# Making the rotated keys of the second attention in the first stage and loading them from HBM

### What does this kernel compute?

```python
# layer 1: attention over ctx, then 32 experts, top 8
x = x + tanh(g_xattn[0]) * L0_xattn(layernorm(x), ctx_512, ...)
x = x + tanh(g_ffn[0]) * L0_ffn(layernorm(x), ...)
# layer 2: attention over the same ctx with 16 heads
kv_r = apply_rope(kv_c, sin_k, cos_k)               # rotated context, [4, 512, 128]
k_r = einsum('bld,hdr->bhlr', kv_r, W_kr)           # keys: 16 heads of 64
scores = einsum('bhsr,bhlr->bhsl', q_r, k_r)
attn = softmax(scores, axis=-1)
ctx_c = einsum('bhsl,bld->bhsd', attn, kv_r)
...
# layer 2: 16 experts, top 2, and a shared one
```

### What was edited?

The context is loaded into the first stage and turned there by GpSimd, a sequence at a time. TensorE transposes it, and makes the keys of two heads in one bank (eight pairs for each sequence, three products a pair); ScalarE copies them, and they are stored to HBM, as is the turned context. The rotation leaves `add_and_transpose`. In the second attention a step loads its keys from HBM, both copies, one step ahead into one of two buffers, and the turned context comes from HBM at its start. The weights of a head are 896 columns instead of 1024.

```diff
@@ first_layer_attention, SyncE
+                sp.dma_start(cos2[:], cos2_in).then_inc(tabs2_s, 16)
+                sp.dma_start(sin2[:], sin2_in).then_inc(tabs2_s, 16)
+                sp.dma_start(ctx2[:], ctx2_in.rearrange("(n p) c -> p n c", p=P)).then_inc(ctx2_s, 16)
+                sp.dma_start(wkr[:], wkr_in).then_inc(wkr_s, 16)
...
+                    if b == 0:
+                        sp.wait_ge(turned_r, B)
+                        sp.dma_start(kv2_out, ctx2[:]).then_inc(sent2, 16)
+                    sp.wait_ge(kr2k_r, H // 2 * (b + 1))
+                    sp.dma_start(kr2_out[:, :, b, :].rearrange("i r s -> r i s"), kr2[:]).then_inc(sent2, 16)
@@ ScalarE
+                def split_keys(b):
+                    act.wait_ge(kt2_r, b + 1)
+                    act.activation(kvT2_hi[:], tr[1][:], ACT.Copy).then_inc(kh2_r, 1)
+
+                def keep_keys(b, some):
+                    for i in some:
+                        if b > 0 and i == 0:
+                            act.wait_ge(sent2, 16 * (b + 1))
+                        act.wait_ge(kr2_r, H // 2 * b + i + 1)
+                        act.activation(kr2[:, i, :], tr[i % 2][:], ACT.Copy).then_inc(kr2k_r, 1)
...
                 act.wait_ge(nb1_r, 2)
+                act.wait_ge(wkr_s, 16)
+                act.activation(wkr_hi[:], wkr[:], ACT.Copy).then_inc(wkh_r, 1)
...
                     if more:
                         normal_sim(b + 1)
+                    split_keys(b)
+                    keep_keys(b, range(2))
                     until(act, d8_r, b + 1)
                     act.activation(ew[:], ew[:], ACT.Exp).then_inc(w8_r, 1)
+                    keep_keys(b, range(2, H // 2))
@@ GpSimd
+                def turn_keys(b):
+                    at = slice(SJ * b, SJ * (b + 1))
+                    pool.wait_ge(turned_r, b)
+                    pool.tensor_tensor(turn[:, :, 0:C // 2], ctx2[:, at, C // 2:C], sin2[:, :, 0:C // 2],
+                                       ALU.mult).then_inc(turn_s, 1)
+                    pool.tensor_tensor(turn[:, :, C // 2:C], ctx2[:, at, 0:C // 2], sin2[:, :, C // 2:C],
+                                       ALU.mult).then_inc(turn_s, 1)
+                    pool.wait_ge(turn_s, 3 * b + 2)
+                    pool.tensor_tensor(ctx2[:, at, :], ctx2[:, at, :], cos2[:], ALU.mult).then_inc(turn_s, 1)
+                    pool.wait_ge(turn_s, 3 * b + 3)
+                    pool.tensor_tensor(ctx2[:, at, :], ctx2[:, at, :], turn[:], ALU.add).then_inc(turned_r, 1)
+
+                pool.wait_ge(tabs2_s, 32)
+                pool.wait_ge(ctx2_s, 16)
+                turn_keys(0)
+                turn_keys(1)
                 power_s(0)
+                turn_keys(2)
+                turn_keys(3)
                 power2(0)
@@ TensorE
+                    if b > 1:
+                        pe.wait_ge(kr2k_r, H // 2 * (b - 1))
...
+                    turned_keys(b)
+                    keys2(b, range(2))
 
                     until(pe, mask_r, b + 1)
...
+                    keys2(b, range(2, H // 2))
                     until(pe, posk_r, b + 1)
...
+                def turned_keys(b):
+                    pe.wait_ge(turned_r, b + 1)
+                    for j in range(SJ):
+                        mm = pe.transpose(tr[1][:, j * P:(j + 1) * P], ctx2[:, SJ * b + j, :], ident[:])
+                    mm.then_inc(kt2_r, 1)
+
+                def keys2(b, some):
+                    pe.wait_ge(kl2_r, b + 1)
+                    pe.wait_ge(wkl_r, 1)
+                    for i in some:
+                        at = slice(P * i, P * (i + 1))
+                        if i >= 2:
+                            pe.wait_ge(kr2k_r, H // 2 * b + i - 1)
+                        pe.matmul(tr[i % 2][:], wkr_hi[:, at], kvT2_hi[:], start=True, stop=False)
+                        pe.matmul(tr[i % 2][:], wkr_hi[:, at], kvT2_lo[:], start=False, stop=False)
+                        pe.matmul(tr[i % 2][:], wkr_lo[:, at], kvT2_hi[:], start=False, stop=True).then_inc(kr2_r, 1)
@@ VectorE
                 moments_sim(pre, 0)
+                dve.wait_ge(wkh_r, 1)
+                dve.tensor_tensor(wkr_lo[:], wkr[:], wkr_hi[:].bitcast(F32), ALU.subtract).then_inc(wkl_r, 1)
...
                     step(dve.tensor_copy(idxf[:], idx8[:].rearrange("p j k -> p (j k)")))
+                    dve.wait_ge(kh2_r, b + 1)
+                    dve.tensor_tensor(kvT2_lo[:], tr[1][:], kvT2_hi[:].bitcast(F32), ALU.subtract).then_inc(kl2_r, 1)
@@ add_and_transpose: GpSimd's rotate(b), its loads, transposes and parts leave
-                rotate(0)
-                with pool.Fori(0, B - 1) as b:
+                with pool.Fori(0, B) as b:
                     power(b)
-                    rotate(b + 1)
-                power(B - 1)
@@ second_layer_attention, SyncE
+                def load_keys(h, b):
+                    for rows in (slice(0, R), slice(R, P)):
+                        sp.dma_start(kraw[b % 2][rows, :], kr_v[ds(h, 1), :, b, :].rearrange("a r s -> (a r) s")).then_inc(
+                            kraw_s[b % 2], 16)
+
                 def step(n, h, b, parity, last, last_head):
+                    if not last:
+                        until(sp, khi_r, n)
+                        until(sp, klo_r, n)
+                        load_keys(h + (b + 1) // B, (b + 1) % B)
...
                 load(0, 0)
+                sp.dma_start(kv[:], kv_in).then_inc(kv_s, 16)
+                load_keys(0, 0)
@@ ScalarE and VectorE
-                    until(act, k_r, n + 1)
-                    act.activation(k2[:], ap[:, 2, :], ACT.Copy).then_inc(khi_r, 1)
+                    until(act, kraw_s[parity], 32 * half + 32)
+                    act.activation(k2[:], kraw[parity][:], ACT.Copy).then_inc(khi_r, 1)
...
-                    dve.tensor_tensor(k3[0:R, :], ap[0:R, 2, :], k2[0:R, :].bitcast(F32),
+                    dve.tensor_tensor(k3[0:R, :], kraw[parity][0:R, :], k2[0:R, :].bitcast(F32),
@@ TensorE
                 def keys(n, b, parity):
-                    w = slice(KK, KK + P)
-                    three(ap[:, 2, :], w_hi[parity][:, w], w_lo[parity][:, w], kvT_hi[:, b * S:(b + 1) * S],
-                          kvT_lo[:, b * S:(b + 1) * S]).then_inc(k_r, 1)
...
                 pe.wait_ge(wqr_s, 16)
+                pe.wait_ge(kv_s, 16)
                 values(0)
```

More of the change, by code:

```diff
@@ L135, in first_layer_attention @@
 def first_layer_attention(nc, cst, X, x_in, ctxT_in, wkT_in, bk_in, gamma_in, beta_in, gk_in, slots,
-                          accs, weights, bounds, tabs, parities, K=K1, E=E1):
+                          accs, weights, bounds, tabs, parities, keys2, K=K1, E=E1):
     with ExitStack() as ctx:
@@ L182, in first_layer_attention @@
         pad_f, pad_row = mem("pad_f", [P, E]), mem("pad_row", [1, E], I32)
+        ctx2_in, cos2_in, sin2_in, wkr_in, kv2_out, kr2_out = keys2
+        ctx2, cos2, sin2 = mem("ctx2", [P, NT, C]), mem("cos2", [P, SJ, C]), mem("sin2", [P, SJ, C])
+        turn, kr2 = mem("turn", [P, SJ, C]), mem("kr2", [P, H // 2, S])
+        kvT2_hi, kvT2_lo = mem("kvT2_hi", [P, S], F32R), mem("kvT2_lo", [P, S], F32R)
+        wkr, wkr_hi, wkr_lo = mem("wkr", [P, H * R]), mem("wkr_hi", [P, H * R], F32R), mem("wkr_lo", [P, H * R], F32R)
         tr = [bank("tr0"), bank("tr1")]
@@ L206, in first_layer_attention @@
         total_r, counts_r, plan_r, planp_r = sem("total_made"), sem("counts_ready"), sem("plan_ready"), sem("plan_rows")
+        ctx2_s, tabs2_s, wkr_s, turn_s, turned_r = (sem(n) for n in ("ctx2_in", "tabs2_in", "wkr_in", "turning",
+                                                                     "turned"))
+        wkh_r, wkl_r, kt2_r, kh2_r, kl2_r = (sem(n) for n in ("wkr_hi", "wkr_lo", "keys_turned", "keys_hi", "keys_lo"))
+        kr2_r, kr2k_r, sent2 = sem("keys_made"), sem("keys_kept"), sem("keys_sent")
         xv = x_in.rearrange("(b j p) d -> b p j d", p=P, j=SJ)
@@ L261, in _ @@
                     sp.dma_start(slots[ds(row, P), :], pad[:]).then_inc(padded, 16)
+                sp.wait_ge(sent2, 16 * (B + 1))
                 sp.wait_ge(padded, 16 * (E + 1))
@@ L1285, with add_and_transpose @@
 QC = Q // P
-WS = DC * P + Q + P
+WS = DC * P + Q
 WR = P + D
-def add_and_transpose(nc, cst, X, accs, ctx_in, cos_k, sin_k, xT_hi, xT_lo, kv, kvT_hi, kvT_lo):
+def add_and_transpose(nc, cst, X, accs, xT_hi, xT_lo):
     with ExitStack() as ctx:
@@ L1300, in add_and_transpose @@
         ve, rstd, nbias = mem("ve", [P, SJ]), mem("rstd", [P, SJ]), mem("nbias", [P, SJ])
-        cos, sin, c_in = mem("cos", [P, SJ, C]), mem("sin", [P, SJ, C]), mem("ctx", [P, SJ, C])
-        t1, t2 = mem("t1", [P, SJ, C]), mem("t2", [P, SJ, C])
         trp = [ctx.enter_context(nc.psum_tensor(f"t_tr{c}", [P, S], F32)) for c in range(DC)]
[L1304 to L1307, removed]
+        acc_in, x_r, var_r, rstd_r, nb_r, n_r, tr_r, hi_r, lo_r, dve_s = (
```

(65 more changed lines are left out.)

### What did one profiled run look like?

How to read it: one execution, slowest core, us unless ns; L and a number is a source line. 1 busy time by engine, 2 the same in 40 slices (tenths; PEclk the granted TensorE clock), 3 DMA queues, 4 the chain that set the end, 5 groups by cost and what they waited for, 6 DMA issues and landing times. The chain is left out here.

```text
span 2716.8 us, 47249 instructions
## 1 busy us (share of the span) xinstructions
PE 2322.8 (85%) x11148; PEld 1756.5 (65%) x11149; DVE 1516.2 (56%) x2981; ACT 1180.1 (43%) x2092; POOL 1224.5 (45%) x1158
## 2 busy tenths in 40 slices
PE   5530999999999549999999999999999995499997
PEld 3330888888888436666666666666666664498997
DVE  5642544544545355656666666666666663534774
ACT  4320555555555334444444444444444443223553
POOL 1775344434444334444444444444445442075665
PEclk8655999999999769999999999999999996599998
DMA  3578788888888630000000000000000003236875
GB/s 135 226 285 301 183 189 186 190 185 186 188 184 184 145 124 1 16 17 16 16 16 16 0 16 16 16 16 16 16 16 0 16 1 132 90 70 175 241 240 138
DMA packets 132222, 285.38 MB, mean 105 GB/s; under 512 B 35216, under 2 KB 39696, under 8 KB 129936
## 3 DMA queue, kind: packets, MB, share of 16 engines
q0 software_dynamic: 43360, 101.25, 18.3%
q1 hardware_dynamic: 80112, 143.75, 16.3%
q10 hardware_dynamic: 8640, 39.33, 4.4%
HBM read 168.82 MB, written 115.43 MB: 105 GB/s over the span
## 5 line engine op out<-in xcount | busy, mean ns | idle before, releaser
L1513 POOL TENSOR_TENSOR X<-X,s_pT 128x512 f32<-128x512 f32 x256 | 323.0, 1297 | 520.0 <-ACT s_pT L1556 520.0
L779 POOL DMA_INDIRECT sum_a<-e_y,e_sidx x146 | 229.3, 1570 | 368.4 <-ACT e_y L824 352.1
L1717 PE MATMUL s_b<-s_pT,kv 128*128 128x512 f32 x512 | 231.4, 595 | 0.0
L1618 DVE TENSOR_REDUCE s_top<-s_a 128x1 f32<-128x512 f32 x256 | 159.0, 683 | 102.4 <-PE s_a L1691 72.6
L936 PE MATMUL e_gu<-e_gw,e_x_hi 128*128 (+1 forms) x584 | 211.3, 362 | 0.0
L888 DVE TENSOR_TENSOR e_hT_lo<-e_ht,e_hT_hi 128x256 fp32r<-128x256 f32 x146 | 62.0, 425 | 255.2 <-ACT e_hT_hi L819 255.2
L937 PE MATMUL e_gu<-e_gw,e_x_hi 128*128 (+1 forms) x584 | 198.0, 339 | 0.0
L938 PE MATMUL e_gu<-e_gw,e_x_lo 128*128 (+1 forms) x584 | 197.8, 339 | 0.0
L1674 PE MATMUL s_a<-s_q,s_wqr 128*128 128x512 f32 x384 | 175.5, 593 | 3.2 <-DVE s_q L1595 1.8
L824 ACT ACTIVATE e_y<-e_dn,e_meta 128x512 f32 (+1 forms) x146 | 100.5, 688 | 172.6 <-PE e_dn L948 157.6
L1509 POOL TENSOR_TENSOR s_s<-s_s,s_pT 128x512 f32<-128x512 f32 x128 | 163.2, 1275 | 22.3 <-POOL s_s L1505 10.0
(11 more groups left out here) (367 smaller groups left out, 6469.0 us busy)
## 6 DMA issues: line engine op xcount, KB each, us to landing
e_x<-slots SPq DMA_DIRECT2D x147, 256.0 KB
f_raw_gu<-in_gu_b SPq DMA_DIRECT2D x17, 1408.0 KB, 6.3
e_raw_gu<-in_gu_a ACTq DMA_DIRECT2D x30, 768.0 KB, 5.2
e_raw_dn<-in_dn_a ACTq DMA_DIRECT2D x30, 512.0 KB, 4.8
f_raw_dn<-in_dn_b SPq DMA_DIRECT2D x17, 768.0 KB, 9.4
slots<-a_pad SPq DMA_DIRECT2D x33, 280.0 KB, 4.8
t_acc<-sum_a SPq DMA_DIRECT2D x8, 1024.0 KB
s_raw<-in_heads SPq DMA_DIRECT2D x16, 512.0 KB
```

Of the source, the lines that this page charges most:

```text
L779: pool.indirect_dma_start(out=accs[s], out_offset=bass.IndirectOffsetOnAxis(ap=sidx[:, s:s + 1], axis=0), in_=y[:, s, :], in_offset=None, ...
L1513: pool.tensor_tensor(rows, rows, y[:, j, :], ALU.add).then_inc(x_r, 1)
L1618: dve.tensor_reduce(top[:, j:j + 1], ap[:, j, :], AX_X, ALU.max).then_inc(top_r, 1)
L1717: mm = pe.matmul(bp[:, 0, :], kv[:, SJ * b + j, :], pT[:, j, :], start=(j == 0), stop=(j == SJ - 1))
```

### How fast was the old version?

| | before |
|---|---|
| median of three runs | 2718.76 us |
| profiled execution, its own time | 2718.9 us |
| its span in the trace | 2716.8 us |
| TensorE matmuls busy | 2322.8 us (85%) |
| VectorE busy | 1516.2 us (56%) |
| ScalarE busy | 1180.1 us (43%) |
| GpSimd busy | 1224.5 us (45%) |
| one ScalarE copy of a 128x512 bank (`s_c_hi`) | 597 ns |
| one 128x512 GpSimd sum (`s_s<-s_s,s_pT`) | 1275 ns |

### What did the forecast say?

The prediction took GpSimd to bound the first stage and TensorE alternating with VectorE the second attention. First stage +19, second attention -9 and between the stages -2 summed to +8 us, so 2727 us, range 2711 to 2739.

### Faster or slower?

New time over old: 1.0093, so slower.

The kernel is slower: 2745.14 us (median of four runs, 2743.84 to 2745.97) against 2719.02 us for the kernel before in the same comparison, a ratio of 1.0093, 95% interval 1.0081 to 1.0106. The prediction was 2727 us, range 2711 to 2739.

A forecast was written before the change was run, and what follows sets the result against it.

The forecast's parts named there:

- The first stage loses about 19 us: First stage: turns, wait for split weights, work ahead of the mask and later per-sequence work together add about 19 us.
- Once the first sequence is routed, GpSimd's scatters set the end of the first stage: First stage: scatters follow at 1.27 us each with only issue gaps; sequence 1's slots are ready about 2 us early.
- The added engine work costs 19 us: First stage: the about 19 us were made up only of work and waits added on GpSimd, VectorE, TensorE and copies.
- the three us foreseen in each later step: First stage, three later sequences: eight copies and 24 products delay the next rows; about 3 us remain each after slack.
- The two turns ahead of GpSimd's power and VectorE's wait for the split weights: Start of the first stage: the turns cost about 5 us after free queue time, the wait an estimated 4.
- The second attention gains 9 us, all in steps to a new head: Second attention: 15 steps leading to a new head gain 0.6 us each, about 9 us; the other 48 gain nothing.
- The part that was priced: Second attention: the 15 steps to a new head, 0.6 us each, about 9 us gained.
- What was counted at nothing: Second attention: the other 48 steps, where TensorE already waits for VectorE and would only wait longer; no gain.
- Between the stages, 2 us less: Between first stage and second attention: removing the rotation saves about 5 us, the context's 1 MB load gives back 3.
- The way to a faster kernel that the prediction named: Second attention: if VectorE starts earlier, the other 48 steps also gain 0.6 us, another 29 us, giving 2698 us.

### Why was the prediction wrong?

The main cause of the slowdown is SyncE's order, which the prediction did not look at. The change lets SyncE wait for a sequence's keys and issue their 2 MB store ahead of the next context load, and ahead of the experts' weights and the pads (32 stores of 280 KB into the experts' slots) at the end. With the stores moved behind these loads, and all other work of the change kept, the kernel took 2718.16 us where the kernel before took 2722.27, a ratio of 0.9988 (0.9976 to 1.0000) instead of 1.0093 (1.0081 to 1.0106).

- **The first stage loses about 19 us: the step that failed.** It lost 51.0. The order of one queue, for which the sum had no term, added about 31 us. The context load of 256 KB was issued 0.5 us behind the 2 MB store, at 90.40 us when TensorE was already at it (it had waited 13.4 us when the products began at 102.65), and landed 12.2 us later; TensorE stood still twice for 26.2 us together, and GpSimd's scatters were broken by 24.9 us of waits. With only the context loaded ahead of the store, the loads went out at 59.81 and 99.32 us and nobody waited for them, though the second took 14.9 us: 23.4 us were gone, though the kernel still made every key. The second load, too, stood 0.5 us behind a store, 1 MB of X, so what helped is that it was issued 33 us before its products. The Trainium skill, "DMA: Bandwidth & Descriptors", section "Queues, rings and completion order", says that on each DMA engine the descriptors of one ring are consumed in ring order, though a later one may finish its write first. The trace agrees: the load landed at 102.6 us (90.40 + 12.2), just behind the store ahead of it (89.92 + 11.1).
- **Once the first sequence is routed, GpSimd's scatters set the end of the first stage.** They did not, even before. There the last scatter ended at 251.15 us, while SyncE's loop of 32 pads ran from 212.30 to 263.06 and the experts started behind it. The loop waits for the routing counts, so the end moves with the last sequence's routing and with all that stands in SyncE's queue ahead of it. After the change the counts' row was ready at 250.76 us and the pads started at 260.63, 9.9 us later (1.1 before). With the last key store alone moved behind the weights, the kernel took 2738.02 us, 9.6 less than the changed kernel would take beside it.
- **The added engine work costs 19 us.** With SyncE's order mended the experts' first product came 19.9 us later than before, so the sum held, in part by luck, as it was not made up as foreseen. 13.7 us lie ahead of the first scatter (10 to 11 were foreseen). Of the three us foreseen in each later step nothing showed: the slots of the last sequence were 14.0 us late. Then 2.9 us come once, at the end: VectorE waits that long for the product that sums the counts, since TensorE makes the last sequence's keys ahead of it. The pads took 53.4 us instead of 50.8, for which there was no term. The two turns ahead of GpSimd's power and VectorE's wait for the split weights, counted at 9 us, did start VectorE's first products 9.0 us later (45.53 against 36.57). Moved to later places they gave nothing back that could be told: the ratio stayed at 1.0089 (1.0065 to 1.0113), as the turns then slowed VectorE's products.
- **The second attention gains 9 us, all in steps to a new head.** It gained 21.3. The part that was priced held: the 15 steps to a new head gave 10.5. (The weights that the prediction called the last, at 1406.81, are the first of the last two; the others load at 1407.24.) What was counted at nothing gave the rest. In the 42 ordinary steps inside the loop TensorE did wait longer for VectorE's rotation (1.14 us instead of 0.45), so that nearly all of the three products' 0.7 us was lost; they gave 0.12 each, 5 us together, which I did not trace further. The prediction also counted six ordinary steps of the last two heads as bound by VectorE. They run outside the loop and were bound by TensorE (in one, the weights loaded on at the usual gaps of 0.24 us, the last two 0.3 us and more after the rotation ended), and gave 0.6 each, 3.6 us. The other 2 us lie at the two ends of the stage.
- **Between the stages, 2 us less.** It was 1.5 us more. Without the rotation, the stage of the sum took 48.9 us instead of 51.4, 2.4 less where 5 were foreseen. From there to the second attention's first maximum it took 32.9 us instead of 28.9, 4.0 more where 3 were foreseen: TensorE's first product there waits for the turned context. The 2.2 us less ahead of the sum lie mostly in the experts' stage, which the change leaves as it was.
- The way to a faster kernel that the prediction named, the other 48 steps gaining 0.6 us each, did not come about; only six of them did.

### What carries over to other kernels?

A store that waits for late results, put into a queue's program, holds up every load written behind it: before adding one, list what that engine issues next and who will wait for it, and place the store behind all loads that are ready to go. Find what ends a stage by following each engine to the barrier, also the ones that only issue transfers; a back-to-back GpSimd was not the end here, a loop of 32 stores at 1.6 us each was. The same holds on TensorE: the product of the counts, for which that loop waits, stood 2.9 us behind the last key products; putting it ahead of them was not tried. Work taken from an engine that is already waiting for another pays little in the steps where that wait is (0.12 of 0.7 us here), and unrolled steps can differ from those in a loop.

### What did the runs show of the hardware?

Elementwise work of GpSimd in SBUF slowed VectorE's products of two SBUF tiles: four of 128x512 took 2.70 us alone, 4.63 with turns beside the first 2.9 us of them, and 4.97 with turns beside them all, and a GpSimd product of 1.26 us took up to 2.13. VectorE's statistics of the similarities, which read PSUM, stayed at 0.70 us beside the same turns. The Trainium skill, "SBUF — State Buffer", section "Who interferes with whom", says that a VectorE instruction with two SBUF inputs contends with a GpSimd instruction that reads SBUF; these numbers agree. A small VectorE instruction with one SBUF tile as input (128x4, with scalars) was held up as well: beside the turns it once took 1.15 us instead of 0.17, and ended at 36.68 us as the GpSimd product beside it did (36.66).
